# G of every group in 32-row quarters over four PSUM banks, and a second group kept in whole float32

### Which function is being tuned?

```
# x: (2048, 39, 16); W0: (39*39, 128); W1: (39*128, 128)
for W in (W0, W1):                        # x0 = xk = x at first
    Wr = W.reshape(39, Hk, 128)           # Hk = 39, then 128
    xk = einsum('bid,bjd,ijh->bhd', x0, xk, Wr)
    outs.append(xk)
y = sum(concatenate(outs, axis=1), axis=-1)   # over d
```

### Which lines change?

Three things change. Group 1 is treated as group 0 was: its stack (160 KB) is loaded behind the three parts of W0, its five operands (1.3 MB) are no longer loaded, five matmuls pick them in the middle of group 0, and its six tiles are one whole-float32 product each, without highs and lows. G of every group takes the form that only the last group had, 16 matmuls of 32 rows and 80 columns into four banks, two of them emptied in one copy by ScalarE and two by VectorE. To free a bank the first operand's copy (`xl`) has one buffer instead of two; the orders of ScalarE, VectorE and GpSimd are laid out anew.

```diff
-        xl = ps("xl", [P, 2, GC])
+        xl = ps("xl", [P, GC])
-        pg = ps("pg", [P, 3, GC])
+        pg = ps("pg", [P, 4, GC])
...
             for k in range(W0_PARTS): load_w0(k)
+            sp.dma_start(xst[:, 1, :], xstack[1]).then_inc(stack_in[1], 16)
             load_pair(0)
             load_w0_full(0)
-            load_x(1, 0)
...
-                if g == 0:
+                if g < WHOLE_GROUPS:
                     pe.wait_ge(w0_sum[t // W0_TILES], 1)
-                    nc.tensor.matmul(acc[:, :], w0_whole(t), f0[:, t, :], start=t == MAIN[0], stop=False)\
+                    nc.tensor.matmul(acc[:, :], w0_whole(t), f_at(g, t), start=t == MAIN[0], stop=False)\
...
+                    if (g, k) == (0, PICK_AT):
+                        pe.wait_ge(stack_ready, 2)
+                        for operand in range(OPERANDS):
+                            pick_out(1, operand)
...
                 for q in range(NQ):
-                    for k in range(2):
-                        rows = slice(HALF * k, HALF * (k + 1))
...
+                    for bank in BANKS:
+                        rows = slice(FOURTH * bank, FOURTH * (bank + 1))
+                        pair = slice(bank % 2 * BH // 2, (bank % 2 + 1) * BH // 2)
+                        o = g_bank(g, bank)[:, BH // 2 * MI * q:BH // 2 * MI * (q + 1)]
+                        last = nc.tensor.matmul(o.rearrange("p (b i) -> p b i", i=MI), x1t[rows, g % 2, q, :],
+                                                xbd[rows, g % XB, pair, q, :], start=True, stop=True)
...
             def left_out(g):
                 act.wait_ge(x_in[0][g % XD], x_slot(g))
-                elif g > 2:
-                    wait_low(act, g - 2, IN_PLACE)
+                if g > 2:
+                    wait_low(act, g - 1, IN_PLACE)
...
-            evacuate(2, BANK_A)
-            evacuate(2, BANK_C)
+            evacuate(2, 0, 2)
...
-            w1_high_part(7)          # was between G's highs at the end
+            w1_high_part(7)          # now ahead of evacuate(7, 0, 1)
```

More of the change, by code:

```diff
@@ L66 @@
 EARLY_ROWS = 4
-BANK_A, BANK_B, BANK_C, BANK_D = range(4)
-LAST_BANKS = (BANK_A, BANK_B, BANK_C, BANK_D)
+BANK_A, BANK_B, BANK_C, BANK_D = BANKS = range(4)
 FOURTH = P // 4
-LANES = {BANK_A: ((0, 0), (1, 0), (2, 0)), BANK_B: ((1, 1), (2, 1), (3, 1)), BANK_C: ((0, 1), (3, 0))}
 WARM = 8
 BRIDGE = 4
+PICK_AT = 4
 STACK = 2 * M
+WHOLE_GROUPS = 2
 UNPACKED = (0, 2, 1, 3)
-FIRST = (0, 1, 3, 2, *POOL_TILES, FULL)
+DVE_ORDER = (0, 1, 3, 2)
+FIRST = (*DVE_ORDER, *POOL_TILES, FULL)
 def chunk_rows(c):
@@ L261, in nth, with picked_nth, unpacked_nth @@
         def nth(tiles, g, t):
+            if tiles is DVE_TILES and g < WHOLE_GROUPS:
+                return len(tiles) * g + DVE_ORDER.index(t) + 1
             return len(tiles) * g + tiles.index(t) + 1
+        def picked_nth(g, k):
+            return OPERANDS * g + k + 1
+        def unpacked_nth(g, k):
+            return len(UNPACKED) * g + UNPACKED.index(k) + 1
         def in_slot(g, slots):
@@ L267, in x_slot @@
         def x_slot(g):
-            return in_slot(g - 1, XD)
+            return in_slot(g - WHOLE_GROUPS, XD)
         def nth_split(tiles, g, t):
-            return nth(tiles, g - 1, t)
+            return len(tiles) * (g - WHOLE_GROUPS) + tiles.index(t) + 1
         def f_at(g, t):
@@ L333, in turn_at, with g_lanes, g_rows @@
         def turn_at(g):
-            return fp[:, 0, :] if g == NG - 1 else pg[:, BANK_C, :]
+            return fp[:, 0, :] if g == NG - 1 else pg[:, BANK_A, :]
         def g_bank(g, bank):
             if g == NG - 1:
-                return (xl[:, 0, :], xl[:, 1, :], fp[:, 1, :], fp[:, 0, :])[bank]
+                return (xl[:, :], fp[:, 1, :], fp[:, 0, :], pg[:, BANK_A, :])[bank]
             return pg[:, bank, :]
-        def g_lanes(g, bank):
+        def g_lanes(g, first, end):
             if g == NG - 1:
[L345 to L353, removed]
+                return g_bank(g, first)[:, 0:BQ * MI].rearrange("p (n i) -> p i n", n=BQ)
+            return pg[:, first:end, 0:BQ * MI].rearrange("p k (n i) -> p i k n", n=BQ)
+        def g_rows(g, first, end):
+            rows = gr[:, :, GB * g + BQ * first:GB * g + BQ * end]
+            return rows if g == NG - 1 else rows.rearrange("p i (k n) -> p i k n", n=BQ)
         def wait_g(eng):
-            eng.wait_ge(g_out, 2 * NG)
+            eng.wait_ge(g_out, NG + 1)
             eng.wait_ge(g_out_dve, NG + 1)
@@ L365, in load_x @@
                 first, end = PARTS[u].start, PARTS[u].stop
-                part = xop[g - 1][P * GC * first:P * GC * end].rearrange("(p k n) -> p k n", p=P, n=GC)
+                part = xop[g - WHOLE_GROUPS][P * GC * first:P * GC * end].rearrange("(p k n) -> p k n", p=P, n=GC)
                 sp.dma_start(xo[:, g % XD, PARTS[u], :], part).then_inc(x_in[u][g % XD], 16)
@@ L400, in blocks @@
                                  xd[g][rows].rearrange("p b q i -> p (b q i)")).then_inc(xbd_in[g % XB], 16)
-            sp.dma_start(xst[:, :], xstack).then_inc(stack_in, 16)
+            sp.dma_start(xst[:, 0, :], xstack[0]).then_inc(stack_in[0], 16)
             sp.dma_start(pick8[:, :, :], pick).then_inc(pick_in, 16)
-            for k in range(W0_PARTS):
-                load_w0(k)
+            load_w0(0)
+            load_w0(1)
+            load_w0(2)
+            sp.dma_start(xst[:, 1, :], xstack[1]).then_inc(stack_in[1], 16)
             load_pair(0)
             load_w0_full(0)
-            load_x(1, 0)
[L409 to L412, removed]
             load_x(2, 0)
             load_x(2, 1)
+            load_x(2, 2)
+            sp.dma_start(idn[:, :], ident).then_inc(ident_in, 16)
+            load_x(2, 3)
             blocks(0)
-            load_x(2, 2)
-            load_x(2, 3)
+            load_w0_full(1)
             load_pair(1)
-            load_w0_full(1)
             blocks(1)
@@ L518, in g_group @@
                     wait_low(pe, g, IN_PLACE)
+                    pe.wait_ge(g_out, g)
                 elif g:
-                    pe.wait_ge(g_out, 2 * g)
+                    pe.wait_ge(g_out, g)
                     pe.wait_ge(g_out_dve, g)
[L522 to L531, removed]
-                for q in range(NQ):
-                    for k in range(2):
-                        rows = slice(HALF * k, HALF * (k + 1))
[L535 to L542, removed]
+                for q in range(NQ):
+                    for bank in BANKS:
[4 more added lines that the diff above has]
+                                                xbd[rows, g % XB, pair, q, :], start=True, stop=True)
                     last.then_inc(g_done, 1)
@@ L547, in _, with pick_out @@
                 nc.tensor.matmul(acc[:, :], zeros[:, 0:H], zeros[:, :], start=True, stop=True)
+            def pick_out(g, k):
+                if g and k == 0:
+                    pe.wait_ge(unpacked, unpacked_nth(0, 0))
+                elif g and k > 2:
+                    if k == 3:
+                        pe.wait_ge(unpacked, unpacked_nth(0, 2))
+                    pe.wait_ge(prod_dve, nth(DVE_TILES, 0, {3: 1, 4: 3}[k]))
+                nc.tensor.matmul(picked_at[g][k], picks[:, k, :], xs[:, g, :], start=True, stop=True)\
+                  .then_inc(picked, 1)
             pe.wait_ge(picks_ready, 1)
@@ L550, in _ @@
             for k in range(OPERANDS):
-                nc.tensor.matmul(picked_at[k], picks[:, k, :], xs[:, :], start=True, stop=True).then_inc(picked, 1)
+                pick_out(0, k)
             for g in range(NG):
@@ L555, in _ @@
                     for _ in range(BRIDGE):
-                        nc.tensor.matmul(pg[:, BANK_B, :], zeros[:, 0:H], zeros[:, :], start=True, stop=True)
+                        nc.tensor.matmul(pg[:, BANK_C, :], zeros[:, 0:H], zeros[:, :], start=True, stop=True)
+                if g == WHOLE_GROUPS:
+                    for k in range(W0_PARTS):
+                        pe.wait_ge(w0_ready[k], 1)
                 if g >= 2:
                     g_group(g - 2)
-                order = MAIN if g else FIRST
+                order = FIRST if g < WHOLE_GROUPS else MAIN
                 for k, t in enumerate(order):
+                    if (g, k) == (0, PICK_AT):
+                        pe.wait_ge(stack_ready, 2)
+                        for operand in range(OPERANDS):
+                            pick_out(1, operand)
                     main(g, t)
@@ L669, in turned_out, with evacuate @@
                   .then_inc(x1t_ready, 1)
-            def evacuate(g, bank):
-                act.wait_ge(g_done, NQ * (g + 1) - (bank == BANK_A and g < NG - 1))
-                nc.scalar.activation(g_rows(g, bank), g_lanes(g, bank), COPY).then_inc(g_out, 1)
+            def evacuate(g, first, end):
+                act.wait_ge(g_done, NQ * (g + 1))
+                nc.scalar.activation(g_rows(g, first, end), g_lanes(g, first, end), COPY).then_inc(g_out, 1)
             def w0_split_high(k):
@@ L705, in result_out @@
```

(226 more changed lines are left out.)

93 lines of the change are left out of this document (41 added, 52 removed).

### Where does the old version spend its time?

One profiled execution on the slowest core, in us unless ns is written; L12 is line 12 of the kernel. 1 busy time (PEld: TensorE's weight loads), 2 busy tenths in 40 slices (PEclk: granted clock), 3 DMA queues, 4 the chain that ended last, 5 costly groups with the idle time before them and its releaser, 6 DMA issues.

```text
span 85.0 us, 1491 instructions; the slowest of 8 cores (82.0 to 85.0 us)
## 1 busy us (share of the span) xinstructions
PE 75.5 (89%) x461; PEld 58.0 (68%) x461; DVE 65.0 (77%) x94; ACT 63.0 (74%) x117; POOL 46.9 (55%) x43
## 2 busy tenths in 40 slices
PE   0997799999799589999999999999999999997920
PEld 0871442875567278778778788688698899996910
DVE  5046779887887999999999989998973597889200
ACT  6228446988999689899889999699888866883010
POOL 3007998586999999619979997426005000071000
PEclk9999999999999999999999999999999999999996
DMA  1598999999999998999999999500000100000010
GB/s 17 130 211 249 326 317 286 271 272 274 341 240 295 392 347 230 288 256 296 325 304 302 317 278 299 153 21 0 0 8 0 62 0 0 0 0 4 0 60 9
DMA packets 8110, 15.26 MB, mean 180 GB/s; under 512 B 1290, under 2 KB 3032, under 8 KB 8102
## 3 DMA queue, kind: packets, MB, share of 16 engines
q1 hardware_dynamic: 8102, 15.16, 61.8%
HBM read 14.89 MB, written 0.26 MB: 178 GB/s over the span
## 4 chain that ended last, share of the span: by engine, by line
PE 54%; SPq 18%; DMA 11%; DVE 5%; ACT 3%; issue 3%; DVEq 0%; ACTq 0%
DMA xo<-xop_dram 11%; PE acc L489 9%; PE pg L541 9%; PE acc L491 8%; PE acc L490 8%; SPq L367 6%; SPq L399 5%; PE acc L598 3%; PE acc L600 3%; PE acc L599 3%; PE pg L507 3%; ACT fh L700 2%; DVE fl L887 2%; PE acc L578 2%; PE acc L586 2%
## 5 line engine op out<-in xcount | busy, mean ns | idle before, releaser
L1027 POOL TENSOR_TENSOR fl<-fs,fh 128x512 fp32r<-128x512 f32 x14 | 18.4, 1323 | 9.1 <-ACT fh L635 9.1
L1015 POOL TENSOR_TENSOR fs<-xo 128x512 f32<-128x512 f32 x14 | 18.3, 1315 | 0.4 <-DMA xo<-xop_dram 0.3
L489 PE MATMUL acc<-fh,w0h 128*128 128x512 f32 x42 | 17.9, 426 | 0.5 <-ACT x L661 0.5
L491 PE MATMUL acc<-fl,w0h 128*128 128x512 f32 x42 | 16.5, 394 | 0.0
L490 PE MATMUL acc<-fh,w0l 128*128 128x512 f32 x42 | 16.4, 392 | 0.0
L848 DVE TENSOR_TENSOR fp<-xl,xo 128x512 f32<-128x512 f32 x21 | 14.3, 695 | 2.6 <-DMA xo<-xop_dram 0.9
L854 DVE TENSOR_TENSOR fl<-fp,fh 128x512 fp32r<-128x512 f32 x21 | 14.1, 684 | 0.6 <-ACT fh L635 0.5
L635 ACT ACTIVATE fh<-fp 128x512 fp32r<-128x512 f32 x21 | 12.3, 594 | 2.0 <-DVE fp L848 1.7
L887 DVE TENSOR_TENSOR fl<-gr,fh 128x1024 fp32r<-128x1024 f32 (+1 forms) x9 | 10.5, 1188 | 2.3 <-ACT fh L700 2.3
L1048 POOL TENSOR_TENSOR w1xl<-w1s,w1xh 128x512 fp32r<-128x512 f32 x2 | 3.2, 1593 | 14.4 <-ACT w1xh L689 14.4
L541 PE MATMUL pg<-xbd,x1t 64*128 64x160 f32 x112 | 9.9, 309 | 0.2 <-DVE gr L873 0.2
(11 more groups left out here) (83 smaller groups left out, 138.3 us busy)
## 6 DMA issues: line engine op xcount, KB each, us to landing
xo<-xop_dram SPq DMA_DIRECT2D x21, 256.0 KB, 7.1
xo<-xop_dram SPq DMA_DIRECT2D x7, 512.0 KB, 9.1
w1s<-w_dram SPq DMA_DIRECT2D x5, 448.0 KB, 8.1
xbd<-xd_dram SPq DMA_DIRECT2D x32, 40.0 KB, 6.3
gr<-w0p_dram SPq DMA_DIRECT2D x3, 256.0 KB, 5.2
xp<-xpairs_dram SPq DMA_DIRECT2D x4, 128.0 KB, 7.2
w1s<-w_dram SPq DMA_DIRECT2D x1, 256.0 KB, 10.9
xst<-xstack_dram SPq DMA_DIRECT2D x1, 157.2 KB
```

The source lines that it names most:

```text
L489: nc.tensor.matmul(acc[:, :], w0h[:, t, :], fh[:, s, t, :], start=t == MAIN[0], stop=False)
L491: nc.tensor.matmul(acc[:, :], w0h[:, t, :], fl[:, s, t, :], start=False, stop=False)\
L1015: nc.gpsimd.tensor_tensor(f_at(g, t), xo[:, g % XD, i, :], xo[:, g % XD, j, :], ALU.mult)\
L1027: nc.gpsimd.tensor_tensor(fl[:, g % 2, t, :], f_at(g, t), fh[:, g % 2, t, :], ALU.subtract)\
```

### What were the times without the change?

| | before |
|---|---|
| time, median of 3 (lowest to highest) | 86.97 us (86.61 to 87.17) |
| the profiled execution: time, span of its slowest core | 86.86 us, 85.0 us |
| spans of the 8 cores, core 0 first | 82.3, 83.2, 82.6, 82.5, 82.7, 85.0, 82.4, 82.0 us |
| busy over the slowest core's span: TensorE, VectorE, ScalarE, GpSimd | 75.5, 65.0, 63.0, 46.9 us |
| busy from 22 to 30 us (of 8.00): TensorE of core 5, core 0 | 6.29, 7.04 us |
| busy from 38 to 46 us: TensorE, VectorE, ScalarE | 8.00, 7.67, 7.36 us |
| bytes moved by DMA | 15.26 MB |
| one copy of G out of PSUM, 480 elements: VectorE, ScalarE | 0.65, 0.57 us |

### What was expected?

TensorE's fixed order was to bound the kernel from about 30 us, with operand waits before. Gains of 0 to 1.4 us by group 3, 1.1 from later G and perhaps 0.4 at the close gave 84.6 us, range 83.1 to 86.3.

### Faster or slower?

The edit cost 1.8% of the run time.

| | before | after |
|---|---|---|
| time, median of 7 runs each (lowest to highest) | 86.89 us (85.85 to 87.22) | 88.60 us (87.57 to 90.28) |
| ratio to the kernel before, 95% interval | | 1.0175 (1.0114 to 1.0237) |
| the profiled execution: time, span of its slowest core | 86.86, 85.0 us | 88.60, 86.3 us |
| bytes moved by DMA | 15.26 MB | 14.10 MB |
| ScalarE starts its copy of x1 of group 0, median of the 8 cores | 14.91 us | 16.53 us |

The kernel is 1.75% slower; a gain had been forecast.

A forecast was written before the change was run, and what follows sets the result against it.

The forecast's parts named there:

- The eighth high part: Closing stretch: taking the eighth high part of W1 out of it was to gain perhaps 0.4 us.
- The early sum: TensorE's work from group 0, laid end to end: group 3's tiles start at 30 to 31 us, gaining 0 to 1.4.
- the price of a pass: Group 1 on TensorE: each whole-float32 pass costs 0.45 us, two a tile, adding 1.0 to 1.3 us over six tiles.
- The picks themselves: Group 1's five picks on TensorE, at 0.23 us each, were to add 1.2 us.
- The slowest core's gain: The slowest core was to gain most, 1.5 to 3 us, because its transfer wait goes.
- its transfer wait: Before group 3's tiles, the slowest core's chain holds 9.05 us of one operand transfer, which was to go.
- G in quarters: G on TensorE: 1.07 us instead of 1.29, saving 0.22 in each of seven groups, 1.5 us in all.
- the strongest way to a loss: One xl buffer and ScalarE's single late G copy: TensorE waits 0.5 us or more per group, 2 to 7; 88.3 us.
- VectorE's longer copies of G: VectorE's copy of G grows from 480 to 640 elements, by some 0.2 us a group.
- The direction named as the less likely one: Whole kernel slower by over 1%, given chance 0.07; faster by over 1% had 0.80.
- The forecast of 2.3 us: Whole kernel: time predicted to fall to 84.6 us, range 83.1 to 86.3.

### Why was the prediction wrong?

**The main cause: the closing order of VectorE.** The prediction gave the closing stretch (from ScalarE's last copy of x1 to its copy of the result) a gain of perhaps 0.4 us, for a high part of W1 that leaves it, and put the other orders laid anew there at nothing, without looking at them. That is the step that failed. W1 is split in high and low parts as the products are, and VectorE's sixth low part of it now stands between its two copies of the last G. TensorE waits for the second copy: a gap of 1.12 us on every core, where the kernel before had none. On two of the eight cores the granted clock then fell to half, which made the closing stretch 21.4 us long instead of 19.8, 1.6 us more. With that one instruction put back ahead of both copies the gap is gone, the stretch is 18.7 us on all cores, and the kernel took 86.54 us instead of 88.60: a ratio of 0.9954 (0.9905 to 1.0003) to the kernel before, where the change had 1.0175 (1.0114 to 1.0237). The same order put into the old kernel made it slower too, by 0.7% (0.1 to 1.4), with a gap of 0.60 us.

Of the 2.06 us between the two times the gap is 1.06 (19.8 less 18.7). For the rest lost clock is the likely cause, and it is not shown to be the order's alone: over all executions 22 of 56 cores of the changed kernel had a mean granted clock below 0.985, 9 of 80 with the order put back, and none of 104 of the kernel before run beside it. But the clock is lost at the start too, which that edit doesn't touch: in the profiles four cores ran group 0 at half rate in the changed kernel and one with the order put back. In a pair of kernels that load the second stack first and differ by the closing order, the ratios differed by about 1.07 us, the gap alone.

**Why the low part was so long.** It took 1.27 us between the copies and 0.69 ahead of them. In the first case GpSimd was at a low part of its own, with 0.71 us to go when VectorE's began, and VectorE's took 0.58 us longer than alone; in the old kernel with the changed closing order 0.20 us were left, and it took 0.06 us longer. The Trainium skill, GPSIMD Engine Reference, section Key points, says that GpSimd shares its SBUF interfaces with VectorE and that they contend when VectorE's instruction has two SBUF inputs, as this one has; the durations agree. The eighth high part, whose forward move was to bring 0.4 us, also brought GpSimd's second low part here, but that one was itself held up (1.72 us instead of 1.27), and nothing shows that it lengthened the wait. The move was worth more than forecast: in the kernel before, GpSimd made that low part near the end, VectorE's low part of G beside it took 1.99 us where others took 1.23, and TensorE waited 0.58 us for it. That wait is gone, and with the closing order put back the stretch is 0.8 us shorter than before.

**What the clock did.** The fall came behind a stretch of 2 us in which TensorE was busy for 0.89. The Trainium skill, TensorE: Matmul & The Clock Gate, section What's actually happening, says that the throttled state is the default and activity releases it; the profile agrees in direction. It isn't certain to happen: the kernel that loads the second stack first has the same gap on all cores, and none of them fell there in its profile.

**The early sum held only on cores at full rate.** It laid TensorE's work end to end, at 0.45 us a pass, and got group 3's tiles to start at 30 to 31 us. They started at 30.4 to 31.5 on four cores of the changed kernel and at 31.7 to 32.8 on the other four (29.5 to 31.4 before). On those other four TensorE ran part of group 0 at half rate, 0.85 us a pass; two of them show a granted clock of 0.50 there. From the first to the eighth pass took 4.9 to 5.5 us, against 3.4 to 4.3 on the full-rate cores and in the kernel before. A second step failed here, the price of a pass, carried over from a trace in which all eight cores ran at 0.43 us a pass from the fourth pass on. Why cores start at half rate stays open. The new order starts the eight warm-up matmuls at 1.46 us instead of 2.13, but one core of eight ran at half rate with that put back, and also one with the closing order alone put back; with twelve warm-up matmuls none did.

The picks themselves, five matmuls that take group 1's operands out of its own small stack (the second stack), cost what was counted: 1.16 us between the eighth and the ninth pass. A wait was put at nothing: they stand in TensorE's fixed order in front of group 0's last tiles and need that stack, which is loaded behind W0, split by ScalarE behind operands and W0's high parts, and summed by VectorE. It cost 0.7 us on the slowest core, 0.3 on one other and 0.1 at most on six; with the closing order put back 0.7 to 1.6 us on three cores. With that stack loaded first the wait is gone on all eight cores, but that kernel was slower (89.32 us), as seven of its cores started at half rate. With neither the wait nor the half rate, x1 of group 0 is copied at 15.3 to 15.8 us on the seven such cores of the kernels with the closing order put back, the stack first, or both; the median before was 14.9.

**The slowest core's gain was credited to the wrong wait.** In the kernel before the slowest core lay 2.4 us behind the median one (85.0 against 82.6 us), and the prediction gave it the largest gain, because its transfer wait goes. That wait did go: from the x1 copy of group 1 to that of group 7 this core needed 39.2 us and the median one 38.0, and in the changed kernel all eight need 36.6 to 36.8. But it was only 1.2 of the 2.4 us. The other 1.2 lay behind the copy of the result: its last output transfer took 2.9 us from issue to landing, and 1.7 on core 0. The DMA issues of core 5, then of core 0, in the kernel before:

```profile
out_dram<-out SPq DMA_DIRECT2D x1, 128.0 KB, 2.9
```

```profile
out_dram<-out SPq DMA_DIRECT2D x1, 128.0 KB, 1.7
```

The change doesn't touch that transfer. And the changed kernel made slow cores of its own: its slowest ran group 0 at half rate, waited 0.7 us for the stack, and fell to half rate again behind the closing gap.

**What was right.** G in quarters costs 1.06 us instead of 1.29, as read from the last group (1.07), and the middle of the kernel became faster by 1.3 us. A first copy with one buffer and a single late copy of G on ScalarE, named as the strongest way to a loss, made no wait: TensorE ran the groups from 3 on at 6.1 us each, without gaps of 0.15 us. VectorE's longer copies of G (0.82 us instead of 0.65) made none either. The direction named as the less likely one came, but by another way than the one that was named; that the loss named there, 88.3 us, lies near the measured 88.6 is chance.

**The balance.** With the closing order put back, the median core ends group 1 1.5 us later, gains 1.3 in the middle and 0.8 in the closing stretch (18.7 against 19.55): 0.6 us at the copy of the result. Over whole executions its median core is ahead by 0.2 us (82.5 against 82.7), and the time by about as much (86.54 against 86.69 us of the kernel before, run beside it). In its profile the last output transfer took 2.7 to 3.4 us on six of eight cores, against 1.7 or 1.8 on seven of eight before, which can account for the difference; why it took longer is not known. The forecast of 2.3 us fell short by the start and by the slowest core, and turned into a loss by one instruction's place.

### What carries over to other kernels?

When a change lays whole orders anew, read the part that nobody speaks of: list, in the closing stretch, what each engine has queued ahead of the operation that the bound engine waits for, and put work that is ready early where that engine would wait anyway. A short gap on TensorE can be priced twice, by itself and by the clock that a core may lose behind it (here two of eight); the slowest of eight cores collects that. Work that is picked or computed instead of loaded still needs its own small transfer, and in TensorE's fixed order everything behind it waits for that. Before a change is credited with the slowest core's lateness, split that lateness by stage up to the last output transfer, since part of it may lie where the change does nothing.

### What was not expected of the hardware?

- One VectorE subtraction of 128x512 took 0.69 us alone and 1.27 us when it began 0.71 us before the end of a GpSimd subtraction with two inputs; one of 128x1024 took 1.23 us alone and 1.99 us when it began 0.91 us before such an end.
- The last output transfer, 128 KB, landed 1.7 or 1.8 us after its issue on some cores of a run and 2.7 to 3.5 us after it on others of the same run.
- A gap of 1.12 us in dense work was followed by half the clock on two of eight cores, for 1.6 us of time each; in the kernel that loads the second stack first, with the same gap on all cores, by none.
- The granted clock reads 1.00 in a stretch in which the matmuls plainly ran at half rate. Core 5 of the kernel with the second stack loaded first, engines by stretch (PE, PEld, DVE, ACT, POOL, granted clock, DMA share, GB/s):

```profile
10.00:12.00 2.00, 2.00 (x4) 0.97 (x3) 1.42 (x2) 0.00 (x0) 2.00 (x3) 1.00 1.04 331
```

Four records in 2 us, for passes that elsewhere start every 0.43 us. Here, near the start, the distance from one matmul to the next tells the clock better than the clock's own column.
